# Cross-attention with experts, two layers: half slots in three tilings, three banks in a ring, one bank for a batch's sums

## The diff under test

Each half slot on TensorE becomes three blocks: row tiling (first pass, scores, shift), column tiling (weighing, negated maxima), whole array (values or keys, then small products). First pass, values, keys and negated maxima go round through three banks in one ring; a use waits until the third use before it is taken. The weighted sums, masked values, masked context and projection of a batch lie in one bank (`window`), which ScalarE copies out once per batch. The masked keys' share is no longer weighed on TensorE: ScalarE takes the exponential of the negated maxima from PSUM, and GpSimd multiplies it with the masked values and adds it to the sums. The denominators' reciprocals are made by VectorE on a turned copy of the sums instead of a TensorE product. The rest of the diff makes tiles (`wvs`, `mcount`) and reorders heads; each product of the masked context stays, and layer 0 projects in two halves of 64 columns.

```diff
+    held = []
+    for s in slots:
+        for half in range(2):
+            if chunk(s + 4):
+                held += [("first", 8 * (s + 4) + 4 * half + i) for i in range(4)]
+            if half == 1 and s % 3 == 2 and 0 <= (s + 1) // 3 < NB:
+                held.append(("neg", (s + 1) // 3))
+            if half == 0 and chunk(s + 4):
+                held.append(("values", s + 4))
+            if half == 1 and chunk(s + 6):
+                held.append(("keys", s + 6))
+    bank = {use: 5 + n % 3 for n, use in enumerate(held)}
+    held_before = {use: held[n - 3] for n, use in enumerate(held) if n > 2}
...
+                    kind, n = held_before[use]
+                    taken = {"first": max_taken, "values": v_copied, "keys": k_copied, "neg": emask_ready}[kind]
+                    pe.wait_ge(taken, n + 1)
...
-                above_zero(pe, max_taken, n - 1)
+                bank_free(use)
                 rows = slice(GR * g, GR * g + GR)
-                pe.matmul(T.psum[0:R2, 5 + n % 2, 0:CHUNK],
+                pe.matmul(T.psum[0:R2, bank[use], 0:CHUNK],
...
-                    above_zero(pe, sums_copied, b)
+                    above_zero(pe, window_copied, copies(b - 1))
...
+                    v, weights = T.v[b % 2][0:KP, t, :], T.probs2[u % 2][0:KP, k, :]
+                    for g in range(NG):
+                        pe.matmul(window[32 * g:32 * g + 32, 0:3 * S], v[:, 3 * VW * g:3 * VW * g + 32],
...
                 if u % 6 == 5:
-                    pe.wait_ge(de_ready, b + 1)
-                    pe.wait_ge(misc_taken, values_taken(b))
-                    weigh(lambda c: T.mv9[b % 2][0:R2, c:c + 32],
-                          T.de[0:R2, :, :].rearrange("r p c -> r (p c)"), False, True).then_inc(sums_ready, 1)
...
+                use = ("neg", b)
+                pe.wait_ge(diag_ready, b + 1)
+                bank_free(use)
+                for g in range(NG):
+                    ins = pe.matmul(T.psum[GR * g:GR * g + GR, bank[use], 0:4 * S], T.ones_b[0:R2, 0:GR],
...
-                if has_den(s):
-                    pe.wait_ge(sums_copied, s // 3)
-                    ins = pe.matmul(seven[:, R2:R2 + 4 * S], T.densel[:, :], T.sums[:, :], start=True, stop=True)
...
+                for t in ((0, 1, 2), (3, 4, 5), (6, 7), (8, 9), (10, 11))[part]:
+                    ins = pe.matmul(window[:, MCTX:MCTX + R2], T.ctx[b % 2][0:KP, t, :],
+                                    T.mkT[0:KP, t, :, :].rearrange("k l q -> k (l q)"),
...
+                src = T.win[(b - 1) % 2][:, MCTX:MCTX + S] if layer == 0 else T.g1[:, b, :]
+                for a in range(2):
+                    pe.matmul(window[:, MV + S * a:MV + S * a + S], T.wvs[:, layer, a, :], src,
...
+                pe.wait_ge(attn_ready, 2 * i + 2)
+                for j in range(4):
+                    ins = pe.matmul(window[:, at:at + n], T.attn[i % 2][:, j, :], T.wo[:, layer, j, col:col + n],
...
             for s in slots:
                 for half in range(2):
                     u = 2 * s + half
-                    first_pass(s + 4, 4 * half)
-                    first_pass(s + 4, 4 * half + 1)
-                    if half == 1:
-                        misc(s)
+                    c = s + 4
+                    first_pass(c, 4 * half)
+                    first_pass(c, 4 * half + 1)
                     if 0 <= u < NU:
                         scores(u)
-                    first_pass(s + 4, 4 * half + 2)
-                    first_pass(s + 4, 4 * half + 3)
+                    first_pass(c, 4 * half + 2)
+                    if 0 <= u < NU:
+                        shift(u)
+                    first_pass(c, 4 * half + 3)
+                    if 0 <= u - 1 < NU:
+                        weigh(u - 1)
+                    if half == 1 and s % 3 == 2:
+                        negated((s + 1) // 3)
                     if half == 0:
-                        values(s)
-                    if 0 <= u - 1 < NU:
-                        weigh_unit(u - 1)
-                    if half == 1:
-                        negated(s)
-                        keys(s)
+                        values(c)
+                    else:
+                        keys(s + 6)
+                    b, part = divmod(u - 1, 6)
+                    if part < 5:
+                        masked_context(b + 1, part)
+                    if part == 1:
+                        masked_values(b)
+                    if part == 4:
+                        project(b)
...
+                exps(2 * s, 0)
+                exps(2 * s, 1)
+                b = s // 3 - 1
+                if s % 3 == 0 and first_window <= b < NB:
+                    if b >= 0:
+                        act.wait_ge(window_ready, b + 1)
...
+                    act.activation(T.win[b % 2][:, first:end], window[:, first:end], ACT.Copy)\
+                       .then_inc(window_copied, 1)
...
+                exps(2 * s + 1, 0)
+                exps(2 * s + 1, 1)
                 c = s + 6
                 if chunk(c):
                     act.wait_ge(k_ready, c + 1)
...
-                    act.wait_ge(earg_ready, b + 1)
-                    above_zero(act, de_ready, b)
-                    act.activation(T.emask[0:R2, :], T.earg[0:R2, :], ACT.Exp).then_inc(emask_ready, 1)
+                    act.wait_ge(mvr_ready, b + 1)
+                    above_zero(act, madd_ready, b - 1)
+                    act.activation(T.emask[b % 2][:, :], T.psum[:, bank["neg", b], 0:4 * S], ACT.Exp,
+                                   bias=T.mask_value[:, layer:layer + 1]).then_inc(emask_ready, 1)
...
+                dve.transpose(T.turned[:, :, :].rearrange("p k r -> p (k r)"), T.sums[:, :]).then_inc(turned, 1)
+                dve.wait_ge(turned, b + 1)
+                dve.reciprocal(T.denrecip[:, :], T.turned[:, :, DH]).then_inc(recip_ready, 1)
...
+                take_max(c, 0)
+                take_max(c, 1)
+                b = s // 3 - 1
+                if s % 3 == 1 and 0 <= b < NB:
+                    reciprocals(b)
+                take_max(c, 2)
+                take_max(c, 3)
                 if s % 3 == 2 and 0 <= (s + 1) // 3 < NB:
                     join((s + 1) // 3)
                 take_max(c, 4)
                 take_max(c, 5)
-                take_misc(s)
+                if s % 3 == 1 and 0 <= b < NB:
+                    reciprocals_back(b)
                 take_max(c, 6)
+                if s % 3 == 2 and 0 <= (s + 1) // 3 < NB:
+                    shift_rows((s + 1) // 3)
...
+                pool.tensor_scalar(e[:, :], e[:, :], 1.0, None, ALU.min).then_inc(emask_bound, 1)
+                pool.wait_ge(emask_bound, b + 1)
+                pool.tensor_tensor(T.madd[:, 0:3, :], e[:, 0:3 * S].rearrange("p (j q) -> p j q", j=3),
+                                   T.mv[:, 0, :].unsqueeze(1).to_broadcast([P, 3, S]), ALU.mult)
+                pool.tensor_tensor(T.madd[:, 3, :], e[:, 3 * S:4 * S], T.mv[:, 1, :], ALU.mult).then_inc(madd_ready, 1)
+                pool.wait_ge(madd_ready, b + 1)
+                above_zero(pool, attn_ready, b)
+                pool.tensor_tensor(T.sums[:, :], win[:, SUMS:SUMS + 4 * S],
+                                   T.madd[:, :, :].rearrange("p j q -> p (j q)"), ALU.add).then_inc(sums_ready, 1)
```

More of the change, by code:

```diff
@@ L115, in _ @@
                 dve.memset(tile[:], value).then_inc(zeroed, 1)
-            for tile in (T.mv9[0], T.mv9[1]):
-                dve.memset(tile[:], 0.0)
+            for layer in range(2):
+                dve.memset(T.mask_value[:, layer:layer + 1], T.masked[layer])
             dve.memset(T.ones_b[:], 1.0)
@@ L195, in _ @@
             ins.then_inc(turned, 1)
+            pe.wait_ge(mkT_made, 4)
+            for t in range(KT):
+                ins = pe.matmul(big[0][:, P:P + R2], T.counter[0:KP, :], T.mkT[0:KP, t, :, :].rearrange("k l q -> k (l q)"),
+                                start=(t == 0), stop=(t == KT - 1))
+            ins.then_inc(counted, 1)
         @block.vector
@@ L247, in _ @@
                 for half in range(2):
-                    after(dve.tensor_copy(
+                    dve.tensor_copy(
                         T.mkT[0:KP, 6 * half:6 * half + 6, layer, :],
-                        big[4 + 2 * layer + half][0:KP, 0:6 * S].rearrange("p (t q) -> p t q", t=6)))
+                        big[4 + 2 * layer + half][0:KP, 0:6 * S].rearrange("p (t q) -> p t q", t=6)).then_inc(mkT_made, 1)
+            dve.wait_ge(counted, 1)
+            dve.tensor_copy(T.mcount[:, :, :].rearrange("p l q -> p (l q)"), big[0][:, P:P + R2])
 def normalise(nc, ctx, T, name, weights=None):
@@ L349, in attention @@
+    attn_ready, last_ready, last_added = sem("attn_ready"), sem("last_ready"), sem("last_added")
     ctx_dram = A["ctx_1024"].rearrange("b (p t) d -> b p t d", t=KT)
-    sums_ps, neg_ps = T.psum[:, 4, 0:4 * S], T.psum[:, 4, 256:256 + 4 * S]
-    seven = T.psum[:, 7, :]
     wk, wv = T.w_t[:, layer, 1], T.w_t[:, layer, 2]
```

(180 more changed lines are left out.)

127 lines of the change are left out of this document (49 added, 78 removed).

## The program it belongs to

```python
def attend(x, ctx, mask, Wq, bq, Wk, bk, Wv, bv, Wo, bo, masked):   # weights of layer 1 are transposed
    Q, K, V = split_heads(x @ Wq + bq), split_heads(ctx @ Wk + bk), split_heads(ctx @ Wv + bv)
    scores = einsum('bhqd,bhkd->bhqk', Q, K) / sqrt(8)
    scores = where(mask, masked, scores)            # masked: -1e20 in layer 0, 1e-9 in layer 1
    out = einsum('bhqk,bhkd->bhqd', softmax(scores), V)
    return merge_heads(out) @ Wo + bo

x = x + attend(layernorm(x), ctx, mask0, ...)      # layer 0
x = x + ffn0(layernorm(x))                         # 32 experts, top 4, and a shared one
x = x + attend(layernorm(x), ctx, mask1, ...)      # layer 1
x = x + ffn1(layernorm(x))                         # 8 experts, top 1
```

## Where the time went without the edit

| | |
|---|---|
| time, median of 3 (lowest to highest) | 2381.31 us (2380.99 to 2381.42) |
| the profiled execution: its own time, span | 2383.39 us, 2381.7 us |
| TensorE products, weight loads: busy | 2090.7 us (88%), 1442.1 us (61%) |
| VectorE, ScalarE, GpSimd: busy | 1433.2 us (60%), 1041.8 us (44%), 477.9 us (20%) |
| TensorE busy from 140 to 840 us (layer 0's attention) | 685.34 of 700 us, granted clock 0.99 |
| TensorE busy from 1340 to 2200 us (layer 1's attention) | 800.18 of 860 us, granted clock 0.98 |

### One profiled run, no edit

One profiled execution on the slowest core, in us unless ns is written; L12 is line 12 of the kernel. 1 busy time (PEld: TensorE's weight loads), 2 busy tenths in 40 slices (PEclk: granted clock), 3 DMA queues, 4 the chain that ended last, 5 costly groups with the idle time before them and its releaser, 6 DMA issues. The chain is left out here.

```text
span 2381.7 us, 73625 instructions
## 1 busy us (share of the span) xinstructions
PE 2090.7 (88%) x31645; PEld 1442.1 (61%) x31646; DVE 1433.2 (60%) x4331; ACT 1041.8 (44%) x1460; POOL 477.9 (20%) x643
## 2 busy tenths in 40 slices
PE   1599999999999999954997799999999999995597
PEld 0257777777777777742443366666666666664343
DVE  4456666666666666636555566666666666663532
ACT  0135555555555555531222255555555555553132
POOL 3012222222222222200000122222232222221000
PEclk9579999999999999976998599999999999998698
DMA  6111111111111111000000110010011001001000
GB/s 103 52 53 54 54 54 55 68 61 58 54 54 54 54 54 65 17 2 0 0 0 0 40 41 28 29 41 28 29 31 38 28 28 41 28 16 37 0 0 15
DMA packets 35729, 87.45 MB, mean 37 GB/s; under 512 B 15384, under 2 KB 22640, under 8 KB 35424
## 3 DMA queue, kind: packets, MB, share of 16 engines
q1 hardware_dynamic: 35424, 82.91, 10.8%
HBM read 81.98 MB, written 0.92 MB: 35 GB/s over the span
## 5 line engine op out<-in xcount | busy, mean ns | idle before, releaser
L603 DVE CUSTOM_DVE_ANT_0 junk<-psum,hide 112x500 bf16<-112x500 f32 x1536 | 962.7, 673 | 565.2 <-PE psum L407 564.9
L558 ACT ACTIVATE arena<-psum 125x896 f32<-125x896 f32 x768 | 680.1, 913 | 530.3 <-PE psum L432 530.3
L421 PE MATMUL psum<-q_blocks,arena 32*125 32x224 f32 x6144 | 423.5, 368 | 24.5 <-ACT arena L558 24.5
L407 PE MATMUL psum<-k_bf,q_blocks_bf 32*112 32x500 bf16 x1536 | 404.7, 414 | 42.9 <-DVE bankmax L603 42.6
L690 POOL CAST k_bf<-arena 128x500 bf16<-128x500 f32 x192 | 115.1, 600 | 1140.6 <-ACT arena L585 1140.6
L440 PE MATMUL psum<-arena 125*32 125x168 f32 x6144 | 336.4, 312 | 1.8 <-ACT arena L558 1.8
L421 PEld LDWEIGHTS psum<-q_blocks,arena 32*125 32x125 f32 x6144 | 290.0, 182 | 63.1 <-issue 51.7
L407 PEld LDWEIGHTS psum<-k_bf,q_blocks_bf 32*112 32x112 bf16 x1536 | 123.6, 124 | 272.2 <-issue 151.2
L520 PE MATMUL psum<-ctxT,w_t 128*128 128x500 f32 x384 | 223.3, 665 | 6.8 <-DMA ctxT<-in_ctx_turned 5.1
L476 PE MATMUL psum<-w_t,ctxT 128*125 128x128 f32 x1536 | 226.1, 292 | 0.0
L444 PE MATMUL psum<-arena 125*32 125x56 f32 x6144 | 216.5, 213 | 0.0
(11 more groups left out here) (194 smaller groups left out, 1942.6 us busy)
## 6 DMA issues: line engine op xcount, KB each, us to landing
ctxT<-in_ctx_turned SPq DMA_DIRECT2D x64, 750.0 KB, 4.3
ctx<-in_ctx SPq DMA_DIRECT2D x32, 750.0 KB
arena<-in_mask_1x1xSxS_ik SPq DMA_DIRECT2D x6, 328.1 KB
w<-in_L_ffn_W SPq DMA_DIRECT2D x3, 512.0 KB
arena<-in_L_ffn_W SPq DMA_DIRECT2D x1, 1024.0 KB, 5.5
arena<-in_L_ffn_W SPq DMA_DIRECT2D x2, 512.0 KB, 7.1
x_rows<-in_x SPq DMA_DIRECT2D x2, 448.0 KB
out_x<-x_rows SPq DMA_DIRECT2D x2, 448.0 KB
```

The source lines that it names most:

```text
L407: pe.matmul(T.psum[0:R2, 5 + n % 2, 0:CHUNK], T.qbf[b % 2][rows, 2 * jj:2 * jj + 2, :].rearrange("r a q -> r (a q)"), T.kbf[rows, j, :], s ...
L421: pe.matmul(T.psum[0:KP, g, 4 * S * t:4 * S * t + 4 * S], T.kf[rows, b % 2, at:at + KP], T.qbd[b % 2][rows, :, :].rearrange("r h q -> r (h ...
L558: act.activation(T.probs2[u % 2][0:KP].rearrange("k t (g c) -> k g t c", g=NG)[:, 2 * h:2 * h + 2], T.psum[0:KP, 2 * h:2 * h + 2, 0:8 * S] ...
L603: dve.tensor_tensor_reduce(out=T.junk[0:R2, n % 2, :], in0=T.psum[0:R2, 5 + n % 2, 0:CHUNK], in1=T.hide[0:R2, layer, CHUNK * j:CHUNK * j + ...
```

## A guess before measuring

TensorE was taken to bound both attention layers: 77 (products removed) + 56 + 29 (order and tiling) + 35 (third bank) - 26 (exponential's wait) = 171 us off 2381, giving 2210 us, range 2115 to 2310 us.

## On the chip

Change in run time: -8.8%.

The changed kernel took 2172.29 us (median of four, 2168.67 to 2177.03) against 2381.36 us before: ratio 0.9121, 95% interval 0.9099 to 0.9143, 209 us less. The profiled execution took 2177.03 us, its span was 2175.3 us.

What follows compares the result with a forecast made beforehand.

Steps and rivals of the forecast that it cites:

- the third bank: At the attention's first passes: a third bank takes away about 35 us of TensorE's 42.9 us idle for VectorE's maxima.
- The row block kept in one piece: Between first passes and scores: whole-array products no longer stand there in 160 slots, 56 us less.
- fewer changes of tiling and the third first pass moved ahead of the shift: In each of 192 slots: interleaving and two fewer tiling changes save a further 0.15 us, 29 us in all.
- the price per split: Where whole-array products precede the scores: the pair of first passes holds TensorE 0.35 us, otherwise nearly nothing.
- The products that left TensorE: On TensorE: denominator product with its wait, about 47 us, and masked share's weighted sum, 30 us; about 77 us less.
- the forecast's 160 splits: Slots with whole-array products between first pass and scores, 96 in layer 0 and 64 in layer 1: 56 us.
- The exponential that frees the bank of the negated maxima: On ScalarE behind the key copy, delaying the next batch's second first pass: 0.4 us for each of 64 batches, 26 us lost.
- The new masked values: On TensorE: the new product of masked values against the old one, difference set at zero.
- The rival: First passes wait behind ScalarE's copies in the common ring, 1.17 us in 192 slots: 225 us back, about 2435 us; slower 0.09.

## Review

### Why the prediction was right, and which of its terms were not

**The direction and the engine were right.** The forecast was 2210 us, with a range of 2115 to 2310 us; the kernel took 2172.3 us. The prediction took TensorE's list as what bounds both attention layers, so that whatever leaves it comes off the time. Two products per batch put back on zeros (a masked weighing and one of the denominators' size), awaited by nobody, cost 72 us where TensorE's rows gave 72 us. The 209 us lie in the half slots: by the starts of the first passes, a typical batch (six half slots) took 28.1 us before and 24.9 us after in layer 0, 25.9 and 22.6 us in layer 1; (3.2 + 3.3) x 32 batches = 208 us. In the profiled executions, whose spans are 206 us apart, 197 us lie between the first and the last first pass of the two layers.

**The main cause is the third bank for the first passes' results, in an order of work that can use it.** With everything changed but only two banks for the first passes, the kernel took 2389.4 us, no faster than the 2382.3 us before: the other parts gain nothing without it. There each half slot lost up to 0.60 us, because third and fourth first pass kept VectorE's pace of 0.60 us per maximum. The ring of three banks alone, in the old order, gave 77 us of the 209 (2305.65 us), because there the value product follows the last first pass at once and inherits its wait for VectorE's maximum (0.19 us idle, halves with values of 3.76 us). In the new order the weighing stands between, the wait is covered, and a half slot with values took 3.51 us instead of 4.11: 0.60 x 192 = 115 us, the largest term. So what the bank is worth depends on the order of work around it: 77 us in the old order, 217 us in the new one, and 115 us counted over the half slots with values alone. These are not shares that add up with the terms below.

**The step that failed: the third bank was put at 35 us**, from the 42.9 us of idle time in the row of the first pass. That row undercounts. The third and fourth first pass of a half started 0.60 us apart at the pace of VectorE's maxima, while only 0.18 us was booked as idle, since the modelled length of the earlier product fills the gap. With two banks in the new order the same blindness was nearly complete: 217 us lost, with TensorE busy 647 of 650 us in a stretch of layer 0; only the busy time of its weight loads there showed it, 493 us against 545 with three banks. The Trainium skill says of these records, on the page "Perfetto Trace Analysis", section "Tensor Engine Instruction (MATMUL, LD_WEIGHTS)", that their end is estimated, not observed. These traces agree, with 0.18 us of idle time booked for a product held back by some 0.5 us (0.60 us between two starts, where the ring leaves 0.10).

**The row block kept in one piece was put at 56 us for 160 halves that whole-array products had split between first passes and scores, and 29 us more for fewer changes of tiling and the third first pass moved ahead of the shift: 85 us.** Splitting 160 halves of the changed kernel again cost 66 us, 0.41 us each. Moving the third first pass back behind the shift cost nothing (2169.8 us). So the price per split, 0.35 us, was a little low, and the further 29 us were mostly not there. The Trainium skill, on the page "TensorEngine Tiling (Array Packing)", section "Key Properties", has a change of tiling mode drain TensorE. The runs agree as far as they go: 0.41 us for two more changes and a pair of first passes left without the scores beside it, which they don't tell apart.

**The products that left TensorE were put at 77 us.** That was the busy time of their rows, 37.7 and 30 us, and the wait of 9.7 us for the denominators. Put back, the products cost 72 us, but that run split 64 halves too, 64 x 0.41 = 26 us, which belong to the forecast's 160 splits. Alone they are 46 us, with the 9.7 us of waiting 56 us: the rows' modelled lengths count too much here, as they count too little of a wait.

**Smaller terms.** The exponential that frees the bank of the negated maxima was guessed at 26 us; it shows as 0.86 us in the 16 batches of layer 1 in which no projection covers it (halves of 4.37 instead of 3.51 us) and as 0.24 us in the other 16 (3.75 us), 18 us in all. The new masked values were set even with the old; a half with them takes 0.39 us more than a plain one (3.90 against 3.51), the old product 0.60 - 0.41 = 0.19 us once its split is taken off, so 13 us of cost. And one gain had no term in the forecast: before, the scores of 30 half slots of layer 1 waited 0.34 us each for ScalarE's exponentials, and after the change this wait is gone, 10 us (all of the scores' waiting fell from 24.5 to 12.0 us).

**The sum.** 115 + 66 + 56 + 10 - 18 - 13 = 216 us, against 209 measured and 171 forecast; the terms come from different runs, and the 7 us between were not traced. One term was too small by 80 us, two together too large by 40: the time fell inside the range, partly because errors cancelled. The rival, that ScalarE's copies in the common ring would hold the first passes up in every slot, did not happen: the third first pass of a half takes its turn behind such a copy, and the shift behind it still started 0.86 to 0.87 us after the scores (500.07 to 500.94), as before the change (506.18 to 507.04), when no first pass stood between. As idle time before the first passes ScalarE caused 12.1 us (the exponential) and 0.7 us (key copies). GpSimd's added work (busy 477.9 to 565.1 us) held TensorE up, as far as the rows show, only at the ends of the two layers: 0.9 us at the start, and 12.1 us in all at the last projection (4.9 us before); VectorE's maxima kept their pace, 673 ns before and 671 after.

### What to carry to other kernels

To price a buffer, compare starts of successive instructions with the consumer's pace; idle time in TensorE's rows is only a lower bound, and a busy share of 99% can hide 0.6 us of waiting in a half slot of 4.1; here the busy time of the weight loads showed it. One more bank pays in full only if the next user in the ring is not issued right behind the last producer: put work between that needs no bank. Before moving a small product, see which wait it covers.

### What was not expected of the hardware

With the projection and the other whole-array products moved behind the first two first passes of the next half slot, 0.72 us of idle time at a batch's boundary in layer 0 was followed by a granted clock of 0.56 over 3.9 us, and that half slot took 7.72 us. In the same run the next boundary had 0.72 us of idle time too, kept a granted clock of 1.00 and took 6.12 us, and so on in turn. The changed kernel has the same idle time at 16 boundaries of layer 1, and the clock stayed at 1.00 over all of them. First the next boundary of that run, then one of the changed kernel (in the windows: start and end, length, busy time of TensorE, and as third figure from the end the granted clock):

```profile
543.00:551.00 8.00, 7.28 (x144) 5.41 (x140) 4.15 (x14) 3.40 (x5) 0.60 (x1) 1.00 0.09 26
```

```profile
1433.13 0.38 PE L437 MATMUL psum<-k_bf,q_blocks_bf 32*112 32x500 bf16 x1 [0.20 <-DVE bankmax L647]
1434.04 0.41 PE L437 MATMUL psum<-k_bf,q_blocks_bf 32*112 32x500 bf16 x1 [0.52 <-ACT emask L634]
```

```profile
1432.00:1436.00 4.00, 3.28 (x58) 2.08 (x62) 2.98 (x10) 1.93 (x4) 0.60 (x1) 1.00 0.02 4
```

So idle time of this length alone does not settle whether the clock falls; what does was not tried.
